# Local attention: scores as 64-row products in two banks, one key copy, masks and half of the weights' transposes ahead of them, set-up by VectorE

## The edit

The keys are copied once, into `kT`, without zeros. Each head's scores become a product of its own over 64 rows: the upper heads of the pairs go to bank `pS[1]`, the lower ones to `pS[0]`, alternating. The heads therefore stand in another order in `pS`, `P` and `PT`, and the scale, the bias and the output product index them so. In TensorE's step both masks come first, then the first half of the transposes of the weights of sequence s-4, then the scores, then the second half; the masks no longer stand behind the wait for the key copy. The output product waits once for both copies of the turned weights. Clearing `xs` and the two bf16 copies move from GpSimd to VectorE, and `kTm` needs no clearing.

```diff
@@ -2184,7 +2184,7 @@
         Bm = [sb(f"B{i}", [S, WH, WD]) for i in range(2)]
         rot = [[sb(f"rot{j}{i}", [S, WH, WD]) for i in range(2)] for j in range(2)]
         V = [sb(f"V{b}", [S, INNER]) for b in range(GB)]
-        qT, kTm = sb("qT", [128, PAIRS, S]), sb("kTm", [128, PAIRS, 2, S])
+        qT, kT = sb("qT", [128, PAIRS, S]), sb("kT", [128, PAIRS, S])
         neg_max, bias = sb("neg_max", [S, WH]), sb("bias", [S, WH])
         P, PT = [sb(f"P{i}", [S, WH, S]) for i in range(2)], sb("PT", [S, WH, S])
         total, rec, oT = sb("total", [S, WH]), sb("rec", [S, WH]), sb("oT", [128, PAIRS, S])
@@ -2243,11 +2243,6 @@
         @block.gpsimd
         def _(pool):
             ph.enter(pool, "pool")
-            nc.gpsimd.memset(xs[:, :], 0.0).then_inc(set_up, 1)
-            nc.gpsimd.memset(kTm[:, :, :, :], 0.0).then_inc(set_up, 1)
-            pool.wait_ge(ph.consts_in, all_consts)
-            nc.gpsimd.tensor_copy(identb[:, :], ident[:, :]).then_inc(set_up, 1)
-            nc.gpsimd.tensor_copy(maskb[:, :], maskf[:, :]).then_inc(set_up, 1)
             for s, g, u, b in seq_steps(pool):
                 if seq(s - 3):
                     n, i = s - 3, (b + 1) % 2
@@ -2275,7 +2270,19 @@
         def _(pe):
             ph.enter(pe, "pe")
             pe.wait_ge(ph.consts_in, all_consts)
-            pe.wait_ge(set_up, 4)
+            pe.wait_ge(set_up, 3)
+
+            def turn_weights(s, b, j):
+                n = s - 4
+                if seq(s - 2):
+                    pe.wait_ge(t_copied, (s - 2) * 2 + 1 + j)
+                else:
+                    pe.wait_ge(pt_copied, n * 2)
+                pe.wait_ge(p_normed, n * 2 + j + 1)
+                for c in range(4):
+                    last = nc.tensor.transpose(pT[j][:, c, :], P[b % 2][:, 4 * j + c, :], ident[:, :])
+                last.then_inc(pt_ready, 1)
+
             for s, g, u, b in seq_steps(pe):
                 for j in range(2):
                     if seq(s - 2):
@@ -2308,26 +2315,24 @@
                     nc.tensor.matmul(pQ[:, :], xs[:, :], wqkv[:, 0:INNER], start=True, stop=True).then_inc(q_ready, 1)
                 if seq(s - 2):
                     n = s - 2
-                    pe.wait_ge(t_copied, (n + 1) * 3)
                     for j in range(2):
                         if seq(n - 1):
                             pe.wait_ge(exp_done, (n - 1) * WH + 4 * j + 4)
                         nc.tensor.matmul(pS[j][:, :, :], identb[:, :], maskb[:, :].unsqueeze(1).to_broadcast([S, 4, S]),
                                          start=True, stop=False, skip_group_check=True)
-                        for c in range(2):
-                            last = nc.tensor.matmul(pS[j][:, 2 * c:2 * c + 2, :], qT[:, 2 * j + c, :], kTm[:, 2 * j + c, :, :],
-                                                    start=False, stop=(c == 1), skip_group_check=True)
-                        last.then_inc(s_ready, 1)
                 if seq(s - 4):
-                    n, i = s - 4, b % 2
-                    for h in range(WH):
-                        if h % 4 == 0 and not seq(s - 2):
-                            pe.wait_ge(pt_copied, n * 2)
-                        if h % 4 == 0:
-                            pe.wait_ge(p_normed, n * 2 + h // 4 + 1)
-                        last = nc.tensor.transpose(pT[h // 4][:, h % 4, :], P[i][:, h, :], ident[:, :])
-                        if h % 4 == 3:
-                            last.then_inc(pt_ready, 1)
+                    turn_weights(s, b, 0)
+                if seq(s - 2):
+                    pe.wait_ge(t_copied, (s - 1) * 2)
+                    for c in range(PAIRS):
+                        for j in range(2):
+                            r = slice(64 * j, 64 * j + 64)
+                            last = nc.tensor.matmul(pS[j][:, c, :], qT[r, c, :], kT[r, c, :], start=False, stop=(c == PAIRS - 1),
+                                                    skip_group_check=True)
+                            if c == PAIRS - 1:
+                                last.then_inc(s_ready, 1)
+                if seq(s - 4):
+                    turn_weights(s, b, 1)
                 if seq(s):
                     if b == 0:
                         pe.wait_ge(loaded[u], (g - u) * 8 + 16)
@@ -2338,11 +2343,10 @@
                     n = s - 4
                     if seq(n - 1):
                         pe.wait_ge(o_copied, n)
-                    for h in range(WH):
-                        if h % 4 == 0:
-                            pe.wait_ge(pt_copied, n * 2 + h // 4 + 1)
-                        r = slice(WD * (h % 2), WD * (h % 2) + WD)
-                        last = nc.tensor.matmul(pO[r, h // 2, :], V[b][:, h * WD:(h + 1) * WD], PT[:, h, :],
+                    pe.wait_ge(pt_copied, n * 2 + 2)
+                    for w in range(WH):
+                        j, c = w % 2, w // 2
+                        last = nc.tensor.matmul(pO[WD * j:WD * j + WD, c, :], V[b][:, w * WD:(w + 1) * WD], PT[:, 4 * j + c, :],
                                                 start=True, stop=True)
                     last.then_inc(pv_ready, 1)
                 if seq(s - 5):
@@ -2363,7 +2367,7 @@
             ph.enter(act, "act")
             nc.scalar.preload_act_table_set(LN_EXP)
             act.wait_ge(ph.consts_in, all_consts)
-            act.wait_ge(set_up, 4)
+            act.wait_ge(set_up, 1)
             def square(n, j, of, ready):
                 if j == 1 and seq(n - 1):
                     act.wait_ge(ss_done, n * 2)
@@ -2378,8 +2382,9 @@
                     for h in range(WH):
                         if h % 4 == 0:
                             act.wait_ge(bias_done, n * 2 + h // 4 + 1)
+                        w = 2 * (h % 4) + h // 4
                         nc.scalar.activation(P[i][:, h, :], pS[h // 4][:, h % 4, :], ACT.Exp, bias=bias[:, h:h + 1],
-                                             scale=rn[i][:, h:h + 1]).then_inc(exp_done, 1)
+                                             scale=rn[i][:, w:w + 1]).then_inc(exp_done, 1)
                 if seq(s - 1):
                     square(s - 1, 1, pK, k_ready)
                 if seq(s - 2):
@@ -2389,9 +2394,7 @@
                     act.wait_ge(t_ready, n * 2 + 1)
                     nc.scalar.activation(qT[:, :, :], pT[0][:, :, :], ACT.Copy).then_inc(t_copied, 1)
                     act.wait_ge(t_ready, n * 2 + 2)
-                    for j in range(2):
-                        r = slice(64 * j, 64 * j + 64)
-                        nc.scalar.activation(kTm[r, :, j, :], pT[1][r, :, :], ACT.Copy).then_inc(t_copied, 1)
+                    nc.scalar.activation(kT[:, :, :], pT[1][:, :, :], ACT.Copy).then_inc(t_copied, 1)
                 if seq(s - 1):
                     square(s - 1, 0, pQ, q_ready)
                 if seq(s - 5):
@@ -2428,7 +2431,10 @@
         @block.vector
         def _(dve):
             ph.enter(dve, "dve")
+            nc.vector.memset(xs[:, :], 0.0).then_inc(set_up, 1)
             dve.wait_ge(ph.consts_in, all_consts)
+            nc.vector.tensor_copy(identb[:, :], ident[:, :]).then_inc(set_up, 1)
+            nc.vector.tensor_copy(maskb[:, :], maskf[:, :]).then_inc(set_up, 1)
             nc.vector.tensor_tensor(tables[:, :, :], tables[:, :, :], scales[:, :, :], ALU.mult).then_inc(tabled, 1)
             nc.vector.memset(ss[:, :, 1], 1e-24).then_inc(tabled, 1)
             dve.wait_ge(tabled, 2)
@@ -2488,7 +2494,7 @@
                         dve.wait_ge(s_ready, n * 2 + j + 1)
                         nc.vector.tensor_reduce(neg_max[:, h], pS[j][:, :, :], AX.X, ALU.max, negate=True).then_inc(max_done, 1)
                         dve.wait_ge(max_done, n * 2 + j + 1)
-                        nc.vector.tensor_tensor(bias[:, h], neg_max[:, h], rn[i][:, h], ALU.mult).then_inc(bias_done, 1)
+                        nc.vector.tensor_tensor(bias[:, h], neg_max[:, h], rn[i][:, j:WH:2], ALU.mult).then_inc(bias_done, 1)
             ph.leave(dve, "dve")
```

## The program it belongs to

```python
def local_attention_part(x, wqkv, qs, ksc, wo):
    h = shift_token(x)                        # second half of the features comes from the token before
    q, k, v = jnp.split(h @ wqkv, 3, axis=-1) # 8 heads x 64 each
    q = l2norm(q) * qs
    k = l2norm(k) * ksc
    q, k = rotary_xpos(q, k)
    sim = jnp.einsum('bhwid,bhwjd->bhwij', bq * QK_SCALE, bk)
    mask = (i < j) | (i > j + WINDOW) | (j == -1)
    attn = softmax(jnp.where(mask, -max, sim))
    o = jnp.einsum('bhwij,bhwjd->bhwid', attn, bv)
    return x + o @ wo
```

## Baseline

| | before |
|---|---|
| median of 3 runs | 3721.69 us |
| profiled execution, its own time | 3715.41 us |
| profiled execution, span | 3713.7 us |
| mean granted TensorE clock | 0.947 |
| PE / ACT / DVE / POOL busy, whole span | 3072.8 / 2539.5 / 2689.8 / 1308.4 us |
| the 650 us from 2040 to 2690 us (first local attention): PE / ACT / DVE / POOL busy | 572.12 / 543.92 / 518.81 / 301.77 us |
| granted clock in that stretch | 1.00 |

### Profiler output for the unedited kernel

How to read it: one execution, slowest core, us unless ns; L and a number is a source line. 1 busy time by engine, 2 the same in 40 slices (tenths; PEclk the granted TensorE clock), 3 DMA queues, 4 the chain that set the end, 5 groups by cost and what they waited for, 6 DMA issues and landing times. The chain is left out here.

```text
span 3713.7 us, 79801 instructions
## 1 busy us (share of the span) xinstructions
PE 3072.8 (83%) x23892; PEld 2191.8 (59%) x23892; DVE 2689.8 (72%) x7216; ACT 2539.5 (68%) x5664; POOL 1308.4 (35%) x1671
## 2 busy tenths in 40 slices
PE   6659998787997387888886888888898888888888
PEld 3326667456887265666554566666654566666654
DVE  6866666755665766888787888888754888888766
ACT  6647776544665245777675888888754888888855
POOL 0012121574444112333233444444421444444433
PEclk8869998888999698999998999999999999999999
DMA  4123233332222544555422000000011000000021
GB/s 155 59 94 89 86 98 115 97 110 68 63 61 66 204 144 136 179 169 179 125 71 84 12 18 23 20 17 23 28 51 61 12 18 23 20 17 23 31 71 56
DMA packets 170819, 276.48 MB, mean 74 GB/s; under 512 B 26042, under 2 KB 100964, under 8 KB 169956
## 3 DMA queue, kind: packets, MB, share of 16 engines
q1 hardware_dynamic: 133876, 146.54, 13.1%
q0 software_dynamic: 36576, 117.92, 9.3%
q10 hardware_dynamic: 176, 9.58, 0.8%
HBM read 196.43 MB, written 87.11 MB: 76 GB/s over the span
## 5 line engine op out<-in xcount | busy, mean ns | idle before, releaser
L2257 POOL TENSOR_TENSOR window_P<-window_P,window_rec 128x512 f32<-128x512 f32 x256 | 265.8, 1039 | 565.4 <-DVE window_rec L2458 565.4
L2381 ACT ACTIVATE window_P<-window_pS,window_bias,window_rn 128x128 f32<-128x128 f32 x1024 | 371.6, 467 | 5.1 <-issue 2.1
L2265 POOL TENSOR_TENSOR window_rot<-window_A,window_B 128x512 f32<-128x512 f32 x256 | 325.9, 1273 | 131.8 <-DVE window_B L2444 131.8
L2318 PE MATMUL window_pS<-window_kTm,window_qT 128*128 128x256 f32 x1024 | 262.8, 379 | 0.0
L2454 DVE TENSOR_REDUCE window_total<-window_P 128x4 f32<-128x512 f32 x256 | 175.5, 686 | 109.2 <-ACT window_P L2381 109.2
L2411 ACT ACTIVATE window_PT<-window_pT 128x512 f32<-128x512 f32 x256 | 139.1, 596 | 166.5 <-PE window_pT L2328 166.5
L1750 DVE SCALAR_TENSOR_TENSOR moe_Hf<-moe_pU,moe_act_g 128x512 f32<-128x512 f32 x208 | 143.3, 689 | 141.7 <-PE moe_pU L1496 84.0
L1607 ACT ACTIVATE moe_act_g<-moe_pG 128x512 f32<-128x512 f32 x208 | 125.9, 605 | 155.6 <-PE moe_pG L1496 106.9
L2318 PEld LDWEIGHTS window_pS<-window_kTm,window_qT 128*128 128x128 f32 x1024 | 195.7, 191 | 34.9
L1428 POOL DMA_INDIRECT expert_rows<-moe_y,moe_xt x144 | 150.4, 1044 | 168.7 <-ACT moe_y L1562 130.3
L809 DVE TENSOR_REDUCE cross_top<-cross_pS 128x4 f32<-128x308 f32 x256 | 121.6, 476 | 115.8 <-PE cross_pS L623 108.5
(11 more groups left out here) (371 smaller groups left out, 9777.8 us busy)
## 6 DMA issues: line engine op xcount, KB each, us to landing
cross_bias<-in_bias POOLq DMA_DIRECT2D x62, 616.0 KB, 5.2
geglu_x<-tokens SPq DMA_DIRECT2D x48, 256.0 KB, 2.7
expert_slots<-in_empty_slots ACTq DMA_DIRECT2D x1, 9360.0 KB, 33.2
moe_xt<-expert_slots SPq DMA_DIRECT2D x36, 260.0 KB, 2.8
cross_x<-tokens SPq DMA_DIRECT2D x32, 256.0 KB, 3.0
cross_xr<-tokens SPq DMA_DIRECT2D x32, 256.0 KB, 3.1
moe_X<-expert_rows SPq DMA_DIRECT2D x16, 512.0 KB, 4.4
ffn_x<-tokens SPq DMA_DIRECT2D x32, 256.0 KB, 2.7
```

What stands on the lines that cost most here:

```text
L2257: nc.gpsimd.tensor_tensor(P[i][:, h, :], P[i][:, h, :], rec[:, h].unsqueeze(2).to_broadcast([S, 4, S]), ALU.mult).then_inc(p_normed, 1)
L2265: nc.gpsimd.tensor_tensor(rot[j][i][:, :, :], A[j][:, :, :], Bm[j][:, :, :], ALU.add).then_inc(rot_done, 1)
L2318: last = nc.tensor.matmul(pS[j][:, 2 * c:2 * c + 2, :], qT[:, 2 * j + c, :], kTm[:, 2 * j + c, :, :], start=False, stop=(c == 1), skip_gro ...
L2381: nc.scalar.activation(P[i][:, h, :], pS[h // 4][:, h % 4, :], ACT.Exp, bias=bias[:, h:h + 1], scale=rn[i][:, h:h + 1]).then_inc(exp_done, 1)
```

## Measured

Change in run time: -3.9%.

| | before | after |
|---|---|---|
| median of 4 runs | 3719.52 us | 3573.36 us (3570.48 to 3575.88) |
| ratio, 95% interval | | 0.9608 (0.9591 to 0.9625) |
| profiled span | 3713.7 us | 3568.9 us |
| median step, from one of VectorE's `floor` reductions (one a sequence) to the next | 10.01 us | 8.96 us |
| first to last `floor`, both local attentions together | 1254.55 us | 1125.62 us |

The kernel is faster by 3.9%. The two spans differ by 144.8 us, of which the loops of the two local attentions give 128.9 us. TensorE's wait at the two starts gives 10.7 us more; the remaining 5 us lie outside the loops and these waits, and no run takes them apart.

What follows compares the result with a forecast made beforehand. TensorE's own work was to bound the local attention loop, at 8.8 us a step instead of 10.0. Over some 126 steps that saves 151 us, the set-up 10: 3722 - 151 - 10 = 3561, predicted as 3562 us, range 3525 to 3645.

Steps and rivals of the forecast that it cites:

- What bounds the loop: Local attention loop: key copies leave the path and TensorE's own work closes it, 10.0 - 0.83 = 9.17 us before other terms.
- The sum: Local attention step: 10.0 us less 0.83 idle, less 0.8 of scores, plus 0.4 given back, about 8.75, taken as 8.8.
- What removes the wait for the keys: TensorE's step: masks and first transposes fill 0.83 us idle, ranked above one key copy saving ScalarE about 0.6 us.
- The scores: TensorE's scores: 64-row halves overlap like the output product's, so two times 0.87 us shrink to about 0.9, gaining 0.8.
- The wait for both copies of the turned weights: Ahead of TensorE's output product: waiting for both copies gives back about 0.4 us a step.
- The set-up: Start of each local attention: TensorE's wait for GpSimd's mask shrinks by about 5 us a layer, 10 in all.
- The case without overlap: TensorE's scores: if the 64-row halves do not overlap, the step is about 9.5 us and the time about 3649 us.
- VectorE as the next limit: Local attention loop: VectorE, busy 8.0 us a step and chained to the exponentials, allows a step of about 8.6 us.

## Afterwards

### Why the prediction was right, and where it was not

The forecast was 3562 us (3525 to 3645), and the change measured 3573.36 us: the direction and the size were right, the step of the loop came out at 8.96 us where 8.8 was expected, two errors in the sum nearly cancelled, and one ranking was not borne out.

**What bounds the loop: right.** The forecast said that the key copies would leave the path and that TensorE's own round would then set the step. The chain of waits after the change stays on TensorE from one output product to the next but for one 0.61 us copy. When the score products were issued one half of the array after the other instead of in turns, the scores grew by 0.55 us and the step by 0.55 us, to 9.51 us (3639.8 us, ratio 0.9799). When ScalarE was given one more 128x512 copy per step, the step stayed at 8.96 us (ratio 0.9624 against the change's 0.9608).

**The main cause of the gain.** Of the 144.8 us between the spans, 128.9 lie in the two loops, where the step fell from 10.01 to 8.96 us. Start to start on TensorE, two things went: 1.00 us between the query projection and the masks, in which TensorE had waited for the second key copy, and 0.64 us of scores, because products of the lower and the upper 64 rows, writing to different banks, run side by side. 0.44 us came back as a longer wait ahead of the output product and 0.14 us as longer transposes.

**The sum: near in part because errors cancel.** The forecast took off 0.83 us for the wait and 0.8 us for the scores and gave 0.4 back. The wait was sized too small by 0.17: 0.83 us is the idle time behind the query projection's modelled end, 1.02 us after its start, but the next row can start after 0.85. The scores' gain was sized too large by 0.16. The longer transposes, 0.14 us, stood at nothing, and they are most of what the step came out above the forecast.

**What removes the wait for the keys: the ranking is not borne out.** The forecast put the new order, in which the masks and the first transposes fill TensorE's idle time, above the single key copy. The order does fill that time by itself, but so nearly does the single key copy with the shorter scores. With the old order put back and one key copy kept, the kernel took 3590.36 us (ratio 0.9666), a step of 9.08 us: the order is worth 0.12 us. With the new order alone, and both key copies and the old scores kept, it took 3603.46 us (ratio 0.9705), a step of 9.10 us: there the order is worth 0.91 us, and all the rest of the change adds 0.14 us. Both remedies act on one wait, and whichever is in place first earns it; a sum that counts it once can come out right, whatever remedy it names. That the key copy no longer holds up the masks is read from the run with the old order put back: there it ends 0.80 us after the query projection's start, against 1.72 in the kernel before. Of these 0.92 us, 0.62 are the copying itself and 0.30 an earlier start of ScalarE; the single copy without the shorter scores was not run, so the shares stay open.

**The scores: right in mechanism, mis-sized.** The forecast expected 0.9 us by analogy with the output product, whose alternating halves put instructions 0.054 us apart, a gain of 0.8 us. They took 1.09 us to the next row, a gain of 0.64. The steady spacing was nearly as forecast, two instructions every 0.112 us against 0.109 in the output product; some 0.1 us more pass behind the first two instructions and again behind the last two. The output product itself takes 1.02 us from its start to the next row; the forecast multiplied the spacing and left out the beginning and the end. In the Trainium skill, "TensorEngine Tiling (Array Packing)", section "Tiling Modes", tiles are said to load weights and multiply in parallel; the trace agrees, with 16 instructions in 1.09 us when the halves alternate and 1.64 us when they don't. What stands directly ahead of the 64-row scores is longer by about 0.1 us: four transposes take 0.53 us there where four others take 0.44, and with the old order put back two masks take 0.53 us where they otherwise take 0.44. The same section of the Trainium skill says that a change of the tiling mode drains the engine. The 0.1 us fit that, but no run changes the mode alone.

**The wait for both copies of the turned weights: right by its sign, about right in size.** The forecast gave +0.4 us without a sum; from the token transpose to the output product it was 0.50 us before and 0.94 after, +0.44. With the new order alone, where the output product still starts at the first copy, the cost shows larger: that distance is 0.20 us, so the wait for both copies takes back 0.74 us there, less 0.21 by which the output product itself is then shorter. That took back most of what the shorter scores gave behind the new order. Heads in an order that needs only the first copy at the start were not tried.

**The set-up: right.** Forecast about 10 us, seen 10.7 us of TensorE's waiting in two layers (27.0 to 16.3).

**The case without overlap: about right.** The forecast put 9.5 us and 3649 us on it; with the halves one after the other the kernel took 9.51 us a step and 3639.8 us (ratio 0.9799), with three pairs of instructions still side by side around the turn.

**VectorE as the next limit** (8.6 us by the forecast, without a sum) was not reached, with VectorE busy 268.25 of 300 us after the change, and was not tried.

### What to carry to other kernels

When a change removes one wait in two ways, count the wait once and don't credit either way until the other has been taken out: here the new order was worth 0.91 us a step by itself and 0.12 us behind the single key copy and the shorter scores. The two halves of the array paid here because their products alternate in the instruction stream; issued one half after the other, the same products took 1.5 times as long. What the interleaving needs from its neighbours belongs into the sum too: with the heads in the order of the two banks, the output product waits for both copies, and that took back 0.44 us of 1.64.

### What the runs showed of the hardware

The weight load of a 64-row product has a median of 0.188 us, against 0.190 us for 128 rows: half the rows load no faster. What paid here was the overlap of the two halves: alternating, two 64-row instructions start within 0.007 us of each other every 0.112 us, from the second pair on; issued one half after the other, mostly one instruction starts every 0.11 us. Even then the loads did not show at full length (16 instructions in 1.71 us, where 16 loads end to end would be 3.0 us).
